# Four graph layers in one kernel: the transitions of the convolution layers in seven pieces, and adding transfers spread anew over loops and gaps

### Which function is being tuned?

```python
def gcn_conv(h, W, b, src, dst, num_nodes):
    h = h @ W
    deg = segment_sum(ones, dst) + 1.0
    dinv = jax.lax.rsqrt(deg)
    norm = dinv[src] * dinv[dst]
    agg = segment_sum(h[src] * norm[:, None], dst)
    agg = agg + h * (dinv * dinv)[:, None]
    return agg + b

h = jnp.maximum(_layernorm(x, axis=-1), 0.0)
for W, b in ((W0, b0), (W1, b1), (W2, b2)):
    h = jax.nn.relu(gcn_conv(h, W, b, src, dst, num_nodes))
x = x + h
```

### What was edited?

Scatters: 44 for each block in the loops instead of 40, one run of 44 in the gap between the loops instead of four of 40, and 20 behind the attention loop (25 * 44 + 20 = 1120, as many as before). The wait for all scatters moves on the transfer queue's engine from ahead of the first table's store to behind it; VectorE waits only until the cells are copied.

Transitions: the rows of a layer stay in A without bias and ReLU. Piece by piece (14 tiles each), VectorE scales A by dinv (by 1 in the first layer), TensorE transposes straight from A, ScalarE adds the bias and takes the ReLU on the transposed tiles (the bias is a column there), TensorE multiplies by W, VectorE evacuates the product times dinv twice (into A and into R), and the split and the store of a piece follow behind. The pass that copied R to A is gone.

```diff
--- before.py
+++ after.py
@@ -54,9 +54,10 @@
     ID = 35
     DC = ID * S * J
     DB = ID * S // (2 * BG)
-    SB = 40
+    SB = 44
     S0 = 2
-    NX = 4
+    NX = 1
+    NY = 20
     TWIN = 2
     MANY = 2048
     QT = 4
...
@@ -71,7 +72,7 @@
     QI = 1
     LI = SI + NQ * QI
     NSC = 2 * (NBLK // 2 - S0) + NX + NBLK
-    DP = NSC * SB
+    DP = NSC * SB + NY
     FAR = 1 << 24
     JR, JS = 8, 32
     assert DB * 2 * BG == ID * S and DC == DP and LI == IT and NU * UB == T and NU % 2 == 0 and BG <= SB <= 2 * BG
...
@@ -455,7 +463,6 @@
                     piece = slice(c * TS, (c + 1) * TS)
                     sp.dma_start(split_rows[:, piece, :], pieces_32[:, piece, :]).then_inc(table_ready, 16)
 
-            sp.wait_ge(scattered, 16 + 16 * DP)
             turned = registers(sp, "sp_turned", 2)
 
             def load_panels():
...
@@ -475,6 +482,7 @@
 
             with sp.Fori(0, 3) as layer:
                 store_pieces(layer * NS)
+                sp.wait_ge(scattered, 16 + 16 * DP)
                 load_panels()
 
             store_pieces(3 * NS)
...
@@ -585,6 +593,8 @@
             copy_block(0, 0)
             pool.reg_add(pool_early, pool_early, 1)
             edge_loop(gat_tab, gath_gat, 0, NBLK // 2, (cell_b, times_b, n + NX))
+            for k in range(NY):
+                scatter(NSC % 2 * SB + k)
             _, first_block = dense_range(pool, "pool")
             with pool.Fori(0, 3) as layer:
                 copy_block(0, first_block * 2)
...
@@ -612,6 +622,8 @@
             for k, w in enumerate((gW0, gW1, gW2)):
                 act.dma_start(w_gcn[:, k * F:(k + 1) * F], w).then_inc(loaded_params, 16)
             act.dma_start(w3_raw[:, :], W3).then_inc(loaded_params, 16)
+            for k, v in enumerate((gb0, gb1)):
+                act.dma_start(bias_cols[:, k + 1:k + 2], v.rearrange("(f a) -> f a", a=1)).then_inc(loaded_params, 16)
             for a in range(2):
                 act.dma_start(att_col[a * F:(a + 1) * F, :], att.rearrange("(f a) -> f a", a=1)).then_inc(loaded_params, 16)
 
...
@@ -739,15 +751,25 @@
                     act.wait_ge(dense_folded, folded)
                     nc.scalar.activation(quad_sum, psC, ACT.Copy).then_inc(dense_moved, 1)
 
+            def high_part(layer, c):
+
+                act.wait_ge(rows_made, layer * NT + 2 * (c + 1))
+                nc.scalar.activation(piece(pieces_r[:, :, 0, :], c), piece(Rv, c), ACT.Copy).then_inc(high_ready, 1)
+
             with act.Fori(0, 3) as layer:
-                act.wait_ge(layer_in, layer + 2)
-                stage_tiles([Hv], layer * NT + G_GCN, ACT.Relu)
-                split_steps(layer)
+                for c in range(NS):
+                    for w in range(2):
+                        act.wait_ge(tiles_turned, layer * NT + (2 * c + w + 1))
+                        nc.scalar.activation(hT[0:F, w * TG * P:(w + 1) * TG * P], ps_turned[w][0:F, 0:TG * P], ACT.Relu,
+                                             bias=bias_cur[:, :]).then_inc(tiles_biased, 1)
+                    if c > 0:
+                        high_part(layer, c - 1)
+                high_part(layer, NS - 1)
                 turn_dense(layer * NS + NS)
             layernorm_steps()
-            split_steps(3)
+            split_steps(0)
             turn_dense(4 * NS)
-            act.wait_ge(layer_in, 6)
+            act.wait_ge(layer_in, 2)
             stage_tiles([Av, Rv], G_SAGE)
 
 
...
@@ -955,10 +977,24 @@
             with pe.Fori(0, 3) as layer:
 
                 wait_apart(pe, pe_count, w_ready, layer + 1)
-                product(F, w_cur[:, :], F, layer * NT + G_GCN, staged_before=layer * NT + 2 * NT)
+                for c in range(NS):
+                    wait_apart(pe, pe_count, tiles_scaled, layer * NS + (c + 1))
+                    for w in range(2):
+                        for k in range(TG):
+                            ins = nc.tensor.transpose(ps_turned[w][0:F, k * P:(k + 1) * P], Av[:, c * TS + w * TG + k, :], ident[:, :])
+                        ins.then_inc(tiles_turned, 1)
+                    for w in range(2):
+                        if c > 0:
+                            pe.wait_ge(rows_made, layer * NT + (2 * c + w - 1))
+                        pe.wait_ge(tiles_biased, layer * NT + (2 * c + w + 1))
+                        for k in range(TG):
+                            at = w * TG * P + k * P
+                            ins = nc.tensor.matmul(ps_product[w][:, k * F:(k + 1) * F], hT[0:F, at:at + P], w_cur[:, :],
+                                                   start=True, stop=True)
+                        ins.then_inc(tiles_times_w, 1)
                 sum_pass()
             sum_pass()
-            product(2 * F, w3[:, :], F, G_SAGE, parts=2, staged_before=5 * NT)
+            product(2 * F, w3[:, :], F, G_SAGE, parts=2, staged_before=2 * NT)
 
 
         @block.vector
...
@@ -1304,7 +1340,9 @@
             link(V.reciprocal(s1[:, :], den[:, :]))
             link(V.tensor_tensor(Av, Av, over_features(s1[:, :]), ALU.mult))
             link(V.tensor_tensor(X[:, :], X[:, :], A[:, :], ALU.add))
-            layernorm_relu().then_inc(layer_in, 1)
+            V.memset(bias_cols[:, 0:1], 0.0)
+            V.memset(mx[:, :], 1.0)
+            link(layernorm_relu(Av))
 
 
             dve.reg_mov(visit, 0)
...
@@ -1396,8 +1434,8 @@
                     V.tensor_tensor(piece(pieces_r[:, :, 1, :], c), piece(Rv, c), piece(pieces_32[:, :, 0:F], c),
                                     ALU.subtract).then_inc(piece_split, 1)
 
-            dve.wait_ge(scattered, 16 + 16 * DP)
-            LINKS = 5
+            dve.wait_ge(cells_copied, 2 * (NSC + 1))
+            LINKS = 3
             with dve.Fori(0, 3) as layer:
                 count = [0]
 
...
@@ -1406,26 +1444,42 @@
                     ins.then_inc(layer_sem, 1)
                     dve.wait_ge(layer_sem, layer * LINKS + count[0])
 
+                V.tensor_copy(bias_cur[:, :], bias_cols[:, bass.ds(layer, 1)])
                 V.tensor_copy(w_cur[:, :], w_gcn[:, bass.ds(layer * F, F)]).then_inc(w_ready, 1)
 
-                def gcn_out(tiles, ps):
-                    ps = ps[:, 0:TG * F].rearrange("p (t f) -> p t f", f=F)
-                    V.tensor_tensor(Rv[:, tiles, :], ps,
-                                    dinv[:, tiles].unsqueeze(2).to_broadcast([P, TG, F]), ALU.mult)
-
-                product_steps(layer * NT + G_GCN, F, gcn_out)
-                V.engine_nop().then_inc(rows_ready, 1)
+                def scale_piece(c):
+                    at = slice(c * TS, (c + 1) * TS)
+                    V.tensor_tensor(Av[:, at, :], Av[:, at, :], mx[:, at].unsqueeze(2).to_broadcast([P, TS, F]),
+                                    ALU.mult).then_inc(tiles_scaled, 1)
+
+                def low_part(c):
+                    dve.wait_ge(high_ready, layer * NS + (c + 1))
+                    V.tensor_tensor(piece(pieces_r[:, :, 1, :], c), piece(Rv, c), piece(pieces_32[:, :, 0:F], c),
+                                    ALU.subtract).then_inc(piece_split, 1)
+
+                for c in range(2):
+                    scale_piece(c)
+                for c in range(NS):
+                    for w in range(2):
+                        at = slice(c * TS + w * TG, c * TS + (w + 1) * TG)
+                        rows = ps_product[w][:, 0:TG * F].rearrange("p (t f) -> p t f", f=F)
+                        by = dinv[:, at].unsqueeze(2).to_broadcast([P, TG, F])
+                        dve.wait_ge(tiles_times_w, layer * NT + (2 * c + w + 1))
+                        V.tensor_tensor(Av[:, at, :], rows, by, ALU.mult)
+                        V.tensor_tensor(Rv[:, at, :], rows, by, ALU.mult).then_inc(rows_made, 1)
+                    if c + 2 < NS:
+                        scale_piece(c + 2)
+                    if c > 0:
+                        low_part(c - 1)
+                low_part(NS - 1)
                 layer_link(V.engine_nop())
-
-                layer_link(V.tensor_copy(A[:, :], R[:, 0:T * F]))
-                split_rows(layer * NS)
                 sum_pass()
 
                 layer_link(V.engine_nop())
-                layer_link(V.tensor_tensor(Av, Av, over_features(dinv[:, :]), ALU.mult))
-                V.tensor_tensor(Hv, Av, over_tiles(vecs[:, bass.ds(layer * F + GB * F, F)]), ALU.add).then_inc(layer_in, 1)
-                layer_link(V.engine_nop())
+                layer_link(V.tensor_copy(mx[:, :], dinv[:, :]))
                 assert count[0] == LINKS
+            link(V.tensor_tensor(Av, Av, over_features(dinv[:, :]), ALU.mult))
+            link(V.tensor_tensor(Hv, Av, over_tiles(vec(GB + 2)), ALU.add))
             link(V.scalar_tensor_tensor(X[:, :], H[:, :], 0.0, X[:, :], ALU.max, ALU.add))
             layernorm_relu(Rv).then_inc(rows_ready, 1)
             link(V.engine_nop())
```

(13 more changed lines are left out.)

### What did one profiled run look like?

One profiled execution on the slowest core, in us unless ns is written; L12 is line 12 of the kernel. 1 busy time (PEld: TensorE's weight loads), 2 busy tenths in 40 slices (PEclk: granted clock), 3 DMA queues, 4 the chain that ended last, 5 costly groups with the idle time before them and its releaser, 6 DMA issues. The chain is left out here.

```text
span 10738.0 us, 187609 instructions
## 1 busy us (share of the span) xinstructions
PE 7150.4 (67%) x43252; PEld 6223.6 (58%) x43253; DVE 4297.0 (40%) x10945; ACT 4117.3 (38%) x6139; POOL 7267.9 (68%) x6169
## 2 busy tenths in 40 slices
PE   4897778787888302666676777775665665664666
PEld 3897777787888302555555556664554454453455
DVE  6665444444455701333333444444223223224223
ACT  0110000001111101333333444442884885786786
POOL 3888888888887545777777777773663663663663
PEclk9998888889999656778888888886897897897898
DMA  7921111111111212333333333332995996897896
GB/s 257 407 64 16 14 14 14 14 14 14 14 14 14 28 1 27 67 65 67 67 66 65 66 67 66 66 66 65 285 287 172 268 288 190 250 290 211 249 288 203
DMA packets 926078, 1261.49 MB, mean 117 GB/s; under 512 B 326189, under 2 KB 615260, under 8 KB 925915
## 3 DMA queue, kind: packets, MB, share of 16 engines
q1 hardware_dynamic: 403691, 987.27, 27.6%
q0 software_dynamic: 519824, 272.26, 17.2%
q10 hardware_dynamic: 2400, 0.53, 0.0%
HBM read 1052.87 MB, written 206.66 MB: 117 GB/s over the span
## 5 line engine op out<-in xcount | busy, mean ns | idle before, releaser
L553 POOL DMA_INDIRECT gath<-sum_tab,idx_block x1792 | 1777.9, 992 | 1556.7 <-issue 922.1
L815 PE MATMUL psAB<-one_hot,arena 128*128 128x128 f32 x15680 | 2298.4, 309 | 633.6 <-DVE one_hot L1122 630.3
L815 PEld LDWEIGHTS psAB<-one_hot,arena 128*128 128x128 f32 x15680 | 2170.1, 215 | 670.1 <-issue 670.0
L553 POOL DMA_INDIRECT gath<-spline_tab,idx_block x1568 | 2030.5, 1295 | 562.5 <-issue 500.8
L527 POOL DMA_INDIRECT dense<-count_block,cell_block x1120 | 1885.1, 1683 | 704.1 <-DMA dense<-count_block,cell_block 373.3
L923 PE MATMUL psCD<-arena_r 128*128 128x512 f32 x5096 | 1490.2, 439 | 658.9 <-ACT arena_r L734 591.1
L553 POOL DMA_INDIRECT gath<-gat_tab,idx_block x1568 | 1522.7, 971 | 484.9 <-issue 369.1
L923 PEld LDWEIGHTS psCD<-arena_r 128*128 128x128 f32 x5096 | 1019.2, 211 | 1007.3 <-issue 807.9
L734 ACT ACTIVATE arena_r<-stage 128x1792 fp32r<-128x1792 f16 x728 | 1203.1, 1689 | 443.1 <-PE psCD L923 291.7
L1353 DVE SCALAR_TENSOR_TENSOR one_hot<-iota_row,tile_base,dstf 128x512 fp32r<-128x512 f32 x632 | 475.6, 753 | 2063.6 <-PE psAB L909 1764.3
L859 PE MATMUL psCD<-ident,arena 128*128 128x128 f32 x1968 | 383.2, 327 | 1369.9 <-DMA gath<-gat_tab,idx_block 1354.5
(11 more groups left out here) (236 smaller groups left out, 9548.3 us busy)
## 6 DMA issues: line engine op xcount, KB each, us to landing
stage<-dense SPq DMA_DIRECT2D x728, 448.0 KB
hT<-dense SPq DMA_DIRECT2D x728, 448.0 KB
dense<-stage SPq DMA_DIRECT2D x182, 896.0 KB
arena<-dst_rows SPq DMA_DIRECT2D x392, 256.0 KB
gath<-sum_tab,idx_block POOLq DMA_INDIRECT x1792
gath<-spline_tab,idx_block POOLq DMA_INDIRECT x1568
gath<-gat_tab,idx_block POOLq DMA_INDIRECT x1568
sum_tab<-arena_r SPq DMA_DIRECT2D x28, 896.0 KB, 9.2
```

What stands on the lines that cost most here:

```text
L553: nc.gpsimd.indirect_dma_start(out=dest[:, s, j, :], out_offset=None, in_=table, in_offset=bass.IndirectOffsetOnAxis(ap=idx_block[:, c:c + ...
L815: nc.tensor.matmul(block, z[:, w, j, k * P:(k + 1) * P], oh32[:, j, :], start=(j == 0), stop=(j == J - 1))
```

### How long did it take before?

| | |
|---|---|
| time, median of 3 (lowest to highest) | 10746.8 us (10741.25 to 10754.75) |
| the profiled execution's own time | 10740.09 us |
| its span in the profile | 10738.0 us |
| GpSimd busy | 7267.9 us (68%) |
| TensorE busy (weight loads) | 7150.4 us (67%) (6223.6 us) |
| VectorE busy | 4297.0 us (40%) |
| ScalarE busy | 4117.3 us (38%) |
| gathers from the spline, attention and sum tables | 1568, 1568, 1792 |
| scatters into the dense matrix | 1120, mean 1683 ns |
| mean granted TensorE clock | 0.839 |

### What was predicted before the run?

GpSimd was taken to bound the kernel where the change acts, then a serial stretch of three engines. Scatters -457 + 20 + 77 + 108 + 10 = -242 us and transitions -83 us gave -325 us: 10420 us, range 10350 to 10485 us.

### What happened to the run time?

The kernel now needs 2.7% less time.

| | before | after |
|---|---|---|
| time, median of 8 runs each (lowest to highest) | 10746.4 us (10733.4 to 10771.2) | 10457.4 us (10426.5 to 10466.7) |
| ratio, with its 95% interval | | 0.9725 [0.9711, 0.9738] |
| the profiled execution's own time | 10740.1 us | 10457.0 us |
| its span | 10738.0 us | 10454.8 us |

The account below looks back on a forecast made before the run.

Parts of the forecast that it names:

- The price in the loops: Spline and attention loops: one more scatter costs 1.62 + 0.30 = 1.92 us; 40 more cost 77 us, 56 more 108 us.
- closer spacing: Loops: waits between scatters that follow each other more closely cost some 10 us.
- the VectorE passes over the first gathers: Start of the attention loop: long VectorE operations lie over the first gathers and cost 20 us.
- the end of the first gap: Between the loops: with 44 scatters the attention table's store decides, landing about 3724 us; gathers start 457 us earlier than 4181.
- Collisions with VectorE: Slower case, chance 0.02: loop scatters collide at 7.7 us each; 96 add 740 us against 540 won, giving 10950 us.
- The 20 transfers in the second gap: Behind the attention loop: 20 scatters, about 4 us each, should end before the first table is stored: free.
- The transitions: Between layers, in pieces: about 17 us less in the first, 33 us in each of two others; sum -83 us.
- The sum passes stay the same: The sum passes between the transitions: no change in their time.

### Why was the prediction right, and which terms were off?

**The main cause.** GpSimd issued 160 adding transfers one after the other in the first gap, the stretch between the spline loop and the attention loop, each waiting for the one before, 3.83 us apart in the median and 4.4 us in the mean, while the attention layer, ready from about 3765 us, waited until 4181 us for its first gather. With 44 of them left there, the attention gathers started 354 us earlier, although the spline loop ahead of them took 81 us longer with the transfers that it took over; the attention loop took 140 us longer with its own. That leaves 213.5 us. With this redistribution alone, and the old transitions, the kernel took 10528.2 us against 10732.3 us, 204 us of the 289.

**The price in the loops** was put at 1.92 us for each transfer, from one transfer and its issue, since the windows showed GpSimd full. It measured 2.0 us in the spline loop, 81 us for 40 (77 predicted), or 2.2 us by the means of four traces with 40 in a block and three with 44. The attention loop grew by 140 us, where 138 had been predicted, as 108 for 56 transfers, 10 for closer spacing and 20 for the VectorE passes over the first gathers. That the sum fits so well is in part luck: the two gathers beside those passes lost 11 us, not 20, and the transfers cost the other 129 us, not 118. In a kernel with none left in the first gap, 20 more in the spline loop cost 46 us and 28 more in the attention loop 55 us, 2.3 and 2.0 us each.

**The mis-sized term was the end of the first gap.** The prediction took the row of the attention table's store, 3708.97 us plus 14.62 us, as its landing (all of its data written), 3724 us. The row covers the issue alone. The view of the kernel before by the tile of the table gives the landing, and it could have been read before the prediction:

```profile
DMA to landing us min/median/max: 16.4/23.6/30.8
```

The second store was issued at 3709.4 us and landed after 30.8 us, at 3740 us; after the change it was GpSimd's last wait (38.06 us, until 3826 us). With 17 us for this, 4 us for the spline loop, 5 us more between that loop's end and the store (cause not shown), and 2 us in the attention loop, this part came to -213.5 us rather than -242 us. The 17 us are read from a row; of the other 11 us some may be no more than the difference between two traces, since four traces with the old spread reached the last attention gather over a range of 32 us. The Trainium skill, page "Perfetto Trace Analysis", section "DMA Instruction — HWDGE (DVE, Sync)", says that what the profiler reports for such an instruction leaves out the movement of the data by the DMA engines; the trace agrees, 14 us against 31 us.

**Collisions with VectorE** were the way in which it could have come out slower, 7.7 us for each of 96 moved transfers. Inside the loops they don't occur: there no adding transfer of the changed kernel took over 3.8 us, and their mean was 1.70 us in the spline loop and 1.63 us in the attention loop (1.67 and 1.63 us before). They stay where VectorE runs passes over all nodes: two attention gathers took 6.47 and 6.39 us instead of 0.95 beside passes of 6.69 us, and in the first gap of the kernel before eleven transfers took 4.4 to 7.75 us instead of 1.56. The Trainium skill, "SBUF — State Buffer", section "🔬 SBUF: two separate sides", tells of an exclusive lock on the port pair that VectorE and GpSimd share, held for the whole instruction by VectorE operations of some kinds, behind which GpSimd can't write descriptors; the lengths of these gathers agree with it, and no run here isolates it.

**The 20 transfers in the second gap** (behind the attention loop) were put at about 4 us each and called free. They came 4.9 us apart and were free: the last had started 40 us ahead of the next gather.

**The transitions**, the work between two sums, now in seven pieces, were put at -83 us: 17, 33 and 33 us less, with some 14 us of it ahead of the first transpose in the second and third, and the rest behind the last product. They gave -80.5 us in the traces (22.9, 26.1 and 31.5 us); run alone with the old spread they gave 81 us in the trace. The mechanism is the one predicted. The first transpose of the second and third transition comes 9.1 to 9.4 us after the last sum instead of 21.0 us or a little more, since two passes over all nodes no longer stand ahead of it (in the first transition it comes 2 us later), and from the last product to the first gather it is 11.9 us instead of 31.5 in all three: 80 us together. How the gain splits over the three is TensorE's clock: its stretch of transposes and products took 50.4 to 56.0 us at a granted clock of 0.67 down to 0.59, with old and new transitions alike. Holding all stores until the last piece was split gave back 52 to 54 us, so two thirds of the gain are stores that run beside the products. The rest, some 27 us, was not tried by itself.

**"The sum passes stay the same"** was the weakest step. Run alone, the transitions won 81 us in the trace, but the kernel only 50 us on one chip and 72 us on another. The four sums took 2892 to 2939 us over eight traces of six kernels, in one line with the time for which TensorE was granted the lower of its two clocks within them (620 to 782 us). In the changed kernel they took 9 us more than before. That the length goes with the clock is measured; that the new transitions bring more of the lower clock was not shown, since two traces of the same kernel before differ by 17 us.

The sum of the parts as measured: -213 (attention) - 80 (transitions) + 9 (sums) = -284 us, against -283 us between the two spans.

### What carries over to other kernels?

Work that an engine does one piece after the other in a gap is cheapest where something else already waits: fill the gap up to the next bound (here the landing of a table) and no further. With 160 transfers in it the layer behind waited some 416 us for its first gather; with 44 GpSimd itself waited 38 us for the table; with none it waited 262 us, and the kernel lost 94 us. A few more than 44 would have fitted into those 38 us and saved the loops some 2 us each; no run tried it. Find that next bound by landings, not by the length of the issuing row. Look for the gain of a pipelined stage mostly at its tail, where stores and splits can run beside the products.

### What did the hardware show beyond that?

- TensorE's granted clock fell although the engine was hardly ever idle. In the transition's transposes and products of the kernel before (8209 to 8261 us, windows view) it was busy for 50.53 of 52 us, with gaps of 0.4 us at most between groups, and the granted clock was 0.66: about two thirds of the stretch at 1.2 GHz. Ahead of it TensorE had stood idle for 20.8 us. But the long stay at the lower clock inside it, from 8222.9 to 8243.3 us, came behind 13.6 us in which the engine had been busy for 13.55 us (windows view, in its order: length, busy us of PE, PEld, DVE, ACT and POOL, granted clock, DMA share, GB/s):

```profile
8192.20:8209.30 17.10, 0.00 (x0) 0.00 (x0) 13.33 (x3) 1.04 (x2) 0.00 (x0) 0.50 0.00 1
8209.30:8222.90 13.60, 13.55 (x89) 11.83 (x90) 6.44 (x8) 2.31 (x4) 0.00 (x0) 0.75 0.00 0
8222.90:8243.30 20.40, 20.40 (x95) 18.08 (x93) 8.30 (x10) 2.89 (x5) 0.00 (x0) 0.50 0.00 0
```

  The 14 instructions of the products of seven tiles took 1.77 us in some pieces and 3.25 us in others. The Trainium skill, "TensorE: Matmul & The Clock Gate", section "HAM oscillation — how this bites in real kernels", ties the lower clock to waits between groups of matmuls; these rows show it with hardly any.
- The same code, on the same inputs, took 721 to 738 us for a sum. By the line through the 32 sums 0.225 us were lost for each microsecond at the lower clock. It would be 0.5 us if TensorE alone set the pace; that it is less fits with ScalarE (597 us busy of about 730) and the transfers (0.90 of the DMA engines' time) holding the sum as well, which no run took apart.
